# Engine queues reordered in a fused attention and mixture-of-experts kernel, with the x sums on VectorE, weight maxima spread by transposition, and the next batch's theta ahead of the output projection

## What was changed

The change does these things.

- On TensorE, theta of batch i+1 is issued in turn i, ahead of batch i-2's output projection, and the spreading of a weight maximum moves behind that projection. The variance over partitions becomes one matmul with two columns in place of two accumulating matmuls with one. The maxima are spread by a transpose in place of a matmul with the identity. In the expert stage the spreading in unit 3 comes after the first two down products.
- The sums of blocks of x move from GpSimd to VectorE for batches 2, 3 and 4 (5 to 7 were there).
- On GpSimd, the inverse deviation for the second layernorm comes after all of the low halves of the weight sums, where it stood between them.
- On ScalarE, the high blocks of the weights move from the end of turns 2 and 5 to between the exponentials of turns 3 and 6; the copy of the attention output (tx) moves ahead of the high halves of x and of the weight sums.
- On VectorE, the reading of the router's logits moves ahead of the scaling of raw weights, and the search for a raw weight's maximum behind the statistics of the attention output.
- The drain's order changes on TensorE, ScalarE and VectorE; there the first up product of unit 0 is issued after the attention of the last batch, and the third products of unit 0 and the first of unit 1 come ahead of a transposition of x.

```diff
@@ -175,9 +175,9 @@
...
         sth = sb("sth", [P, 6])
-        mvh = sb("mvh", [P, 2])
+        mvh = sb("mvh", [P, 3])
+        dh2 = mvh[:, 2:3]
         muh = sb("muh", [P, 1])
-        dh2 = sb("dh2", [P, 1])
         veh = sb("veh", [P, 1])
@@ -191,7 +191,7 @@
...
         ps_mu = bank[7][:, 0:1]
-        ps_var = bank[7][:, 1:2]
+        ps_var = bank[7][:, 1:3]
         ps_router = bank[7][:, 16:16 + CT * 2 * E]
@@ -491,12 +491,10 @@
...
 
-            def w_low_sums(n, between=lambda: None):
+            def w_low_sums(n):
                 e, w = n // 3, n % 3
...
                 for n in range(4):
-                    if n == 2:
-                        between()
                     last = nc.gpsimd.tensor_tensor(wfl[e % 2][w][:, WS1 + n], sums_view(e % 2, w)[:, n],
@@ -537,7 +535,7 @@
...
             def turn(i, has):
-                if has(4):
+                if has(4) and i < 6:
                     x_sums(i - 4)
@@ -564,12 +562,16 @@
...
 
-                if i >= 2:
-                    (w_sums, w_low_blocks, w_low_sums)[(i - 2) % 3]((i - 2) // 3, deviation)
+                if i in (2, 5):
+                    w_sums((i - 2) // 3, deviation)
+                if i in (3, 6):
+                    w_low_blocks((i - 3) // 3, deviation)
+                if i in (4, 7):
+                    w_low_sums((i - 4) // 3)
+                    deviation()
 
...
                 inverse_deviation_h(6)
-                x_sums(4)
                 x_low(4)
@@ -666,6 +668,10 @@
...
                 nc.scalar.copy(tg[TX], ps_g[q % 2][:]).then_inc(g1_ready, 1)
+                if q > 0:
+                    first_products_up(q)
+
+            def first_products_up(q):
                 act.wait_ge(u_mm["p1"], q + 1)
@@ -735,7 +741,7 @@
...
                 since(act, var_mm, i - 1)
-                nc.scalar.activation(dh2[:], ps_mu, ACT.Square, bias=mvh[:, 0:1], scale=-1.0)
+                nc.scalar.activation(dh2, ps_mu, ACT.Square, bias=mvh[:, 0:1], scale=-1.0)
                 since(act, z1_done, i - 1)
@@ -763,6 +769,10 @@
...
                                              accum_out=rsum[:, j:j + 1]).then_inc(exp_done, 1)
+                        if j == 1 and i in (3, 6):
+                            w_high_blocks((i - 3) // 3)
+                if has(1):
+                    tx_of(i)
                 if has(2):
@@ -770,12 +780,6 @@
...
                     nc.scalar.activation(wrh, wr_raw[:], ACT.Copy, scale=scale[:, NW:NW + 1]).then_inc(wrh_ready, 1)
-                if i == 3:
-                    w_high_sums(0)
-                if i == 6:
-                    w_high_sums(1)
-                if has(1):
-                    tx_of(i)
                 if has(0):
@@ -789,11 +793,10 @@
...
                     x_copied(i - 3)
+                if i in (3, 6):
+                    w_high_sums((i - 3) // 3)
+                if has(3):
                     x_high(i - 3)
-                if i == 2:
-                    w_high_blocks(0)
-                if i == 5:
-                    w_high_blocks(1)
 
@@ -803,30 +806,31 @@
...
                 tx_of(8)
+                first_products_up(0)
                 x_copied(5)
...
                 route_inhibition(0)
+                route_weights(0)
                 hid_of(9)
-                route_weights(0)
                 gate11(0)
+                high11(0)
                 normalised_2(9)
-                high11(0)
                 x_high_sums(5)
+                gate22(0)
                 x_copied(6)
+                high22(0)
                 x_high(6)
+                gate21(0)
+                gate12(0)
                 normalised_2(10)
-                gate22(0)
+                high21(0)
+                first_products(1)
+                high12(0)
                 x_high_sums(6)
-                high22(0)
                 x_copied(7)
-                gate21(0)
                 x_high(7)
-                high21(0)
-                gate12(0)
-                first_products(1)
                 x_high_sums(7)
-                high12(0)
                 w_high_down(2)
@@ -1071,7 +1075,7 @@
...
                 dve.wait_ge(var_mm, i - 1)
-                nc.vector.tensor_scalar(veh[:], ps_var, LN_EPS, None, ALU.add).then_inc(veh_ready, 1)
+                nc.vector.tensor_scalar(veh[:], ps_var[:, 0:1], ps_var[:, 1:2], LN_EPS, ALU.add, ALU.add).then_inc(veh_ready, 1)
 
@@ -1092,7 +1096,7 @@
...
                 dve.wait_ge(sth_done, i)
-                nc.vector.bn_aggr(mvh[:], sth[:]).then_inc(mvh_ready, 1)
+                nc.vector.bn_aggr(mvh[:, 0:2], sth[:]).then_inc(mvh_ready, 1)
 
@@ -1133,6 +1137,8 @@
...
                     copy_probT(i, 3, has)
+                if has(4) and i >= 6:
+                    x_sums(i - 4)
                 if has(2):
@@ -1147,17 +1153,17 @@
...
                     router_weights_maximum()
-                if i in (1, 4, 7):
-                    weights_maximum((i - 1) // 3)
                 if i == 2:
...
                     statistics_h(i)
+                if has(5):
+                    read_logits(i - 5)
+                if i in (1, 4, 7):
+                    weights_maximum((i - 1) // 3)
                 if i in (2, 5):
...
                     w_in_place((i - 2) // 3)
-                if has(5):
-                    read_logits(i - 5)
                 if has(-1) and i != 0:
@@ -1175,6 +1181,7 @@
...
                 copy_probT(8, 1, has_of(8))
+                x_sums(4)
                 copy_probT(8, 3, has_of(8))
@@ -1184,27 +1191,27 @@
...
                 variance_h(9)
+                route_distances(0)
+                z_second(9)
                 statistics_2(8)
-                z_second(9)
-                route_distances(0)
-                shift_2(9)
                 sum_w(0)
                 hidden11(0)
+                shift_2(9)
                 attention_added(9)
                 x_sums(5)
+                sum_22(0)
                 statistics_2(9)
-                weights_scale(2)
+                sum_21(0)
+                hidden22(0)
                 shift_2(10)
-                w_in_place(2)
-                read_logits(4)
-                sum_22(0)
-                sum_21(0)
-                x_sums(6)
-                hidden22(0)
                 sum_12(0)
...
                 hidden12(0)
+                read_logits(4)
+                x_sums(6)
+                weights_scale(2)
                 sum_u2(1)
+                w_in_place(2)
                 x_sums(7)
@@ -1314,8 +1321,6 @@
...
                 sum_w(q)
-                if q == 2:
-                    route_zone(1)
                 if q == 3:
@@ -1332,6 +1337,7 @@
...
                 if q == 2:
+                    route_zone(1)
                     route_top(M1)
@@ -1388,8 +1394,12 @@
...
                 product(q, 0, "p1", ps_g[q % 2], True, g_mm)
+                if q > 0:
+                    products1_up(q)
+
+            def products1_up(q):
                 if q % 4 == 0:
-                    pe.wait_ge(wl_ready, e * 3 + 2)
+                    pe.wait_ge(wl_ready, q // 4 * 3 + 2)
                 since(pe, u21_ready, q)
@@ -1477,13 +1487,14 @@
...
 
-            def theta_and_phi(i, has):
+            def theta(i):
                 pe.wait_ge(in2_loaded, i * 16 + 16)
-                if has(1):
-                    pe.wait_ge(exp_done, i * TT)
+                since(pe, exp_done, i * TT)
                 for k in range(CT):
...
                 last.then_inc(theta_mm, 1)
+
+            def phi_of(i):
                 pe.wait_ge(in1_ready, i * CT + CT)
@@ -1492,8 +1503,7 @@
...
                 pe.wait_ge(mu_ready, i - 1)
-                nc.tensor.matmul(ps_var, mean_w[:], mvh[:, 1:2], start=True, stop=False)
-                nc.tensor.matmul(ps_var, mean_w[:], dh2[:], start=False, stop=True).then_inc(var_mm, 1)
+                nc.tensor.matmul(ps_var, mean_w[:], mvh[:, 1:3], start=True, stop=True).then_inc(var_mm, 1)
 
@@ -1580,17 +1590,15 @@
...
                 since(pe, w_scaling, 5 * n - 4)
-                nc.tensor.matmul(ps_max(n), am[:, n:n + 1].broadcast_to([P, P]), ident[:], start=True, stop=True) \
-                    .then_inc(am_spread, 1)
+                nc.tensor.transpose(ps_max(n), am[:, n:n + 1].broadcast_to([P, P]), ident[:]).then_inc(am_spread, 1)
 
...
                 pe.wait_ge(wr_am, 1)
-                nc.tensor.matmul(ps_max_router, am[:, NW:NW + 1].broadcast_to([P, P]), ident[:], start=True, stop=True) \
-                    .then_inc(wr_spread, 1)
+                nc.tensor.transpose(ps_max_router, am[:, NW:NW + 1].broadcast_to([P, P]), ident[:]).then_inc(wr_spread, 1)
 
...
                 if has(0):
-                    theta_and_phi(i, has)
+                    phi_of(i)
                 if i == 0:
@@ -1618,10 +1626,12 @@
...
                     spread_router_maximum()
+                if has(-1):
+                    theta(i + 1)
+                if has(2):
+                    attention_out(i, has)
```

(11 more changed lines are left out.)

## The computation

```
# attention block, for each of 8 batches; x and ctx are (8, 256, 512)
x1     = layernorm(x)
theta  = theta_w @ ctx + theta_b          # (512, 128)
phi    = phi_w @ x1 + phi_b               # (128, 512)
p      = softmax(theta @ phi)             # (512, 512)
g      = g_w @ x1 + g_b
t      = p @ g
h      = relu((t - mean(t)) / sqrt(var(t) + eps) * ln_gamma + ln_beta)   # mean, var over all of t
x      = x + tanh(g_xattn) * (out_w @ h + out_b + ctx)
# expert block: 8 experts, hidden width 512, every token through every expert
x2     = layernorm(x)
w      = golden_weights(x2 @ Wr / temperature)
out    = sum over e of w[e] * ((silu(x2 @ Wg[e]) * (x2 @ Wu[e])) @ Wd[e])
x      = x + tanh(g_ffn) * out
```

## Baseline

| what | value |
|---|---|
| time, median of 3 runs | 1099.96 us (1099.84 to 1100.76) |
| the profiled execution's own time | 1100.4 us |
| its span in the profile | 1098.5 us |
| TensorE (PE) busy | 1074.1 us, 98% of the span |
| VectorE (DVE) busy | 642.0 us, 58% |
| GpSimd (POOL) busy | 493.0 us, 45% |
| ScalarE (ACT) busy | 428.7 us, 39% |
| 87 to 112 us: PE busy, granted TensorE clock | 23.07 of 25.00 us, 0.93 |
| 187 to 212 us: PE busy, granted TensorE clock | 22.45 of 25.00 us, 0.98 |
| 280 to 700 us: PE busy, granted TensorE clock | 420.00 of 420.00 us, 1.00 |

### Its profile

The page is one execution under the profiler, slowest core; times in us unless marked ns, Lnnn a source line. Parts: engine busy times, 40 slices in busy tenths (PEclk is TensorE's granted clock), DMA queues, the critical chain, the costliest instruction groups (busy, mean ns, idle before and its releaser), DMA issues.

```text
span 1098.5 us, 13724 instructions
## 1 busy us (share of the span) xinstructions
PE 1074.1 (98%) x5078; PEld 516.2 (47%) x5078; DVE 642.0 (58%) x1108; ACT 428.7 (39%) x637; POOL 493.0 (45%) x460
## 2 busy tenths in 40 slices
PE   9998988899999999999999999999999999999999
PEld 6555554344444444444444444444444444444444
DVE  4878767787645554556455545555555555554444
ACT  4687764444314432433233423333233314432221
POOL 3379884556316631554135522563166316631111
PEclk9999999999999999999999999999999999999999
DMA  6121100111101110001001110111011101100112
GB/s 211 40 90 64 41 18 1 39 39 39 39 1 39 39 39 1 11 29 42 36 1 39 39 39 1 39 39 39 1 39 39 39 1 39 39 1 1 39 38 77
DMA packets 22209, 39.68 MB, mean 36 GB/s; under 512 B 2688, under 2 KB 3584, under 8 KB 22144
## 3 DMA queue, kind: packets, MB, share of 16 engines
q1 hardware_dynamic: 21008, 38.29, 10.5%
q10 hardware_dynamic: 1136, 0.53, 0.2%
HBM read 34.62 MB, written 4.19 MB: 35 GB/s over the span
## 4 chain that ended last, share of the span: by engine, by line
PE 85%; DVE 6%; POOL 3%; issue 2%; ACT 2%; DMA 1%; SPq 0%; DVEq 0%; POOLq 0%; ACTq 0%
PE bank L1376 16%; PE bank L1379 16%; PE bank L1378 16%; PE bank L1449 10%; PE bank L1448 10%; PE bank L1447 10%; PE bank L1525 1%; PE bank L1572 1%; PE bank L1536 1%; POOL xl L461 1%; PE bank L1485 1%; PE bank L1489 1%; PE bank L1514 1%; DMA tiles<-in_ctx_dram 1%; POOL wset L500 1%
## 5 line engine op out<-in xcount | busy, mean ns | idle before, releaser
L1376 PE MATMUL bank<-xh,wset 128*128 128x512 f16 x896 | 340.2, 380 | 7.3 <-DVE tiles L1001 1.9
L1378 PE MATMUL bank<-xl,wset 128*128 128x512 f16 x896 | 340.1, 380 | 0.0
L1379 PE MATMUL bank<-xh,wset 128*128 128x512 f16 x896 | 339.9, 379 | 0.0
L517 POOL TENSOR_TENSOR slot_l<-tiles,slot_h 128x512 f16<-128x512 f32 x128 | 148.2, 1158 | 420.3 <-ACT slot_h L681 420.1
L681 ACT CAST slot_h<-tiles 128x512 f16<-128x512 f32 x128 | 79.1, 618 | 395.6 <-PE bank L1449 164.1
L1447 PE MATMUL bank<-wset,slot_h 128*128 128x512 f16 (+1 forms) x516 | 194.7, 377 | 0.6 <-POOL slot_l L517 0.6
L1448 PE MATMUL bank<-wset,slot_h 128*128 128x512 f16 (+1 forms) x516 | 194.7, 377 | 0.0
L1449 PE MATMUL bank<-wset,slot_l 128*128 128x512 f16 (+1 forms) x516 | 194.7, 377 | 0.0
L1295 DVE SCALAR_TENSOR_TENSOR acc<-bank,coef,acc 128x512 f32<-128x512 f32 x127 | 94.8, 750 | 152.0 <-PE bank L1449 151.1
L1001 DVE TENSOR_TENSOR tiles<-bank,tiles 128x512 f32<-128x512 f32 x160 | 110.3, 689 | 80.6 <-PE bank L1379 43.5
L1004 DVE SCALAR_TENSOR_TENSOR tiles<-bank,h_scale,tiles 128x512 f32<-128x512 f32 x160 | 119.6, 747 | 57.9 <-PE bank L1379 57.3
(11 more groups left out here) (169 smaller groups left out, 1133.9 us busy)
## 6 DMA issues: line engine op xcount, KB each, us to landing
raw<-in_L_ffn_Wg_dram SPq DMA_DIRECT2D x8, 1024.0 KB, 5.2
raw<-in_L_ffn_Wu_dram SPq DMA_DIRECT2D x8, 1024.0 KB, 5.1
raw<-in_L_ffn_Wd_dram SPq DMA_DIRECT2D x8, 1024.0 KB, 5.2
tiles<-in_ctx_dram SPq DMA_DIRECT2D x8, 512.0 KB, 3.6
out_dram<-acc SPq DMA_DIRECT2D x15, 256.0 KB, 2.0
acc<-in_x_dram SPq DMA_DIRECT2D x7, 512.0 KB, 5.9
acc<-in_x_dram ACTq DMA_DIRECT2D x1, 512.0 KB, 4.3
wset<-in_L_xattn_ln_gamma_dram SPq DMA_DIRECT2D x1, 256.0 KB, 3.9
```

The lines of the kernel that those rows point to most:

```text
L517: nc.gpsimd.tensor_tensor(slot_l[:, o], of, slot_h[:, o], ALU.subtract).then_inc(hl_ready, 1)
L1376: nc.tensor.matmul(ps[:], a, xh[:, form_x, k, tok], start=(fresh and k == 0), stop=False, skip_group_check=True)
L1378: nc.tensor.matmul(ps[:], a, xl[:, form_x, k, tok], start=False, stop=False, skip_group_check=True)
L1379: last = nc.tensor.matmul(ps[:], b, xh[:, form_x, k, tok], start=False, stop=(k == 1), skip_group_check=True)
```

## A guess before measuring

The prediction took TensorE, busy 98% of the span, to bound the kernel. Savings of 2.7 + 2 + 3.5 + 1 + 2, about 11 us, gave 1089 us, with 1081 to 1097 in 8 cases of 10.

## On the chip

New time over old: 0.9965, so close to no change.

The changed kernel takes 1096.24 us (median of 8 runs, 1095.10 to 1097.59) against 1100.30 us (8 runs, 1099.18 to 1102.66). The ratio is 0.9965, with a 95% interval of 0.9955 to 0.9974. That is about 4 us or 0.35% faster, where 11 us were forecast.

The account below looks back on a forecast made before the run.

Parts of the forecast that it names:

- TensorE bounds the kernel: Whole kernel: TensorE busy 98% of the span; nearly all its 24 idle us lie in the attention stage and drain.
- Work removed: TensorE: 25 maxima spread by transposition give 2.7 us, mostly in the full expert stage; eight dropped variance matmuls about 2 us.
- Gaps closed: Turn 5: logits read first and theta filling the queue end a 1.93 us wait and slow projection, about 3.5 us back.
- New gaps in the turns: Attention-stage turns: no term in the sum; only the slower case named softmax delays, in turns 3, 6 and 7.
- Theta fills the queue: Turn 5, TensorE: theta fills the queue; with the logits first, this should give back about 3.5 us.
- The x sums on VectorE: Turns 6 and 7: sums leaving GpSimd end VectorE's 1.62 us wait for the inverse deviation; 1 us for both turns.
- the forecast's slower case: Turns 3, 6, 7: x sums and weight copies each delay softmax some 1.7 us; drain stalls cost 5 us: about 1103 us.
- The drain: 2 us: Drain, idle 5.4 us of 25: the new order may win 2 us there and in smaller gaps, or open others.
- the chance for faster: Whole kernel: faster by over 0.2% with chance 0.92; within 0.2% 0.04; slower by more 0.04.

Follow-up runs that it names:

- the work alone: Kernel before, with only the one-matmul variance and the maxima spread by transposition put in, no queue reordered: 1096.83 us, ratio 0.9972.

## Review

### Why the prediction was wrong: the waits that it closed came back elsewhere

The main cause, outright: the kernel became 4 us faster because TensorE has less to do (3.1 us, measured alone, interval 2.0 to 4.2) and because the drain is better ordered (about 2.6 us more, ratio 0.9948 against 0.9972, two small moves in the expert units included; in the traces the drain took 68.6 us with its new order and 70.7 with the work alone). The reordering of the turns gave nothing: with all of it left out the kernel took 1094.61 us against 1096.24 us with it. The forecast of 1089 us had counted 4.5 us for it.

- *TensorE bounds the kernel; time can change by work that goes away or by gaps in the first stage.* Right. From 280 to 700 us TensorE was busy 420.00 of 420.00 us before and after, and 20 of the 24 idle us of before lay in the first 240 us.
- *Work removed: 2.7 us for 25 spreads by transposition, 2 us for eight variance matmuls.* The spreads came as priced: from the first down product to the end of the span 2.2 us are won with the work alone, 2.3 us with the whole change. The variance was counted too high. By the times, the two parts together gave 3.1 us where 4.7 was counted, and 4.7 lies outside the interval; what the first stage gave of it is about 0.9 us where 2.5 was counted. The time that TensorE saved in the turns went in part into its waits: with the work alone, its wait for the logits in turn 6 grew from 1.78 to 2.41 us.
- *Gaps closed: the logits come first and theta fills the queue, which gives back about 3.5 us in turn 5.* This is the step that failed. The mean's wait of 1.93 us did go, and the stretch that held it is 2.2 us shorter. But the wait was only where TensorE met VectorE's queue. With the logits' move alone put into an otherwise unreordered turn, the same scaling and normalising stood in that queue ahead of what TensorE needed next: it waited 1.91 us for the normalised x, right behind theta, with slow matmuls behind the wait again, and the time was 1095.75 us against 1094.61 us without the move. The other half of the 3.5 us, the slow projection behind the wait, was no fixed price: with only TensorE's work taken away the same wait was 1.94 us, and the projection behind it took 1.96 us where it had taken 3.60.
- *New gaps in the turns: nothing in the sum.* The changed kernel has some. Ahead of the stretch in which the logits waited, in turn 5, TensorE waits 2.22 us for VectorE's copy of the transposed softmax, and the scores behind it took 3.30 us in place of 1.88. The logits' move cannot have made this wait, as VectorE reads them 9 us later. Theta's new place makes a part of it: put in by itself beside the earlier logits, it raised this wait from 0.33 to 1.56 us, and theta put back in the changed kernel lowered it to 1.36. In turn 7 the scores wait 2.38 us for ScalarE's copy of theta, behind the cast of 1.90 us that the change put there; with ScalarE's old order this wait is gone.
- *Theta fills the queue.* It was counted as free, since TensorE idles there. But it stands ahead of the projection, and VectorE's addition, the second layernorm's statistics and, in turn 3, the freeing of the raw weights and with it the load of the next x hang on the projection. In turn 3 the addition waited 2.09 us for it, before the change 0.61 us, and that load was issued at 75.6 us, before at 74.4. Put in by itself beside the earlier logits, theta's place made the kernel 3.7 us slower (ratio 1.0002 against 0.9968). In the changed kernel most of this is hidden, because ScalarE now copies the attention output ahead of its cast of 1.90 us, so that the mean is ready in time; with ScalarE's old order put back, the kernel took 1100.63 us, the whole gain lost. Two of the change's moves cancel each other.
- *The x sums on VectorE: 1 us.* Not seen: with two batches' sums back on GpSimd the kernel took 1095.97 us, the same ratio of 0.9965, with intervals that could hide 1 us. The forecast had itself said that the sums cost VectorE about as much as the wait that they end, so nothing stood behind the 1 us. In turn 6 the wait is 2.15 us with the sums on GpSimd, and the sums take 1.8 us on VectorE. Nor did they, ahead of the row maxima, hold up the softmax at a net cost of 1.7 us a turn, as the forecast's slower case had it.
- *The drain: 2 us.* Right in size, which is partly luck, as the 2 us were a guess at a part of the idle time; that other gaps might open was said. The largest gap of before, 4.35 us ahead of the transposition of x, shrank to 1.07 us, and a new one of 4.57 us for the logits stands 11 us behind it, again with TensorE's clock down after it. Both gaps changed in every kernel with the new drain and in none with the old one. A better place for those logits was not tried.
- The range, 1081 to 1097 us, holds the time at its upper end, and the chance for faster was right; the sum was not, since it added closed gaps as if each were on a path of its own.

What stays open: by which of their moves the turns lose the 1.6 us between 1096.24 and 1094.61 us, and whether they lose it at all. The intervals overlap, and undoing the place of the inverse deviation, of the x sums or of theta changed nothing that can be told from the noise.

### What to carry to other kernels

When TensorE waits for an instruction that stands late in another engine's queue, moving that instruction forward may be worth only the time until the next operand that comes from the same queue, which here was nothing: add up the queue's work to that operand before counting the wait as a gain. Work put into a gap of the fullest engine is not free if what it is put ahead of releases other engines; ask who waits for the instruction that it delays. Work taken off an engine in a stretch where it is full was the safe part of this change, and such a part should be measured alone, so that the rest has to show its own worth. A matmul that ran at the lower clock behind a wait is not a gain to be counted with the wait, unless other executions show it too.

### What the runs showed of the hardware

A wait of TensorE of about 2 us was sometimes followed by the lower clock and sometimes not, and its length did not decide it. A wait of 1.93 us for the logits had a projection of 3.60 us behind it before the change; with only TensorE's work taken away, a wait of 1.94 us at the same place had one of 1.96 us. Windows of the changed kernel (stretch, its length, then busy time of PE, PEld, DVE, ACT and POOL, the granted clock as a share of 2.4 GHz, DMA share, GB/s), behind its wait of 2.22 us in turn 5 and around its wait of 2.38 us in turn 7:

```profile
97.00:100.50 3.50, 3.50 (x7) 1.69 (x6) 2.66 (x4) 2.08 (x6) 3.50 (x5) 0.56 0.00 0
...
134.00:138.00 4.00, 2.48 (x11) 1.50 (x12) 3.14 (x5) 3.36 (x7) 4.00 (x6) 1.00 0.39 134
```

The same stretches with the inverse deviation put back between the low halves, where the waits were 1.83 and 2.37 us:

```profile
97.00:100.50 3.50, 3.50 (x11) 1.59 (x10) 2.59 (x6) 1.45 (x4) 3.42 (x6) 1.00 0.00 0
...
134.00:138.00 4.00, 3.72 (x9) 1.99 (x10) 2.10 (x4) 2.07 (x4) 4.00 (x5) 0.63 0.78 260
```

Means of 0.56 and 0.63 say that a good part of the stretch ran at the lower level, 1.2 GHz; each time four matmul records that take 1.88 us at the upper one took 3.0 to 3.3 us. So such an event is worth 1.1 to 1.4 us here, and 1.7 us with the 3.60 us of before, about the size of the differences that single undos were meant to show. With the x sums put back on GpSimd the wait of turn 5 was 2.29 us, longer than the changed kernel's 2.22, and the scores behind it took 1.88 us.

Four x sums of VectorE took 0.41 to 0.43 us each when GpSimd was idle and 0.88 to 1.37 us beside GpSimd's subtractions, and GpSimd's own instructions stretched with them. In the drain of the changed kernel, first on VectorE, then on GpSimd:

```profile
187.41 0.41 DVE L953 TENSOR_TENSOR wset<-wset 128x256 f32<-128x256 f32 x1
...
193.66 1.22 DVE L953 TENSOR_TENSOR wset<-wset 128x256 f32<-128x256 f32 x1
194.80 1.37 DVE L954 TENSOR_TENSOR wset<-wset 128x256 f32<-128x256 f32 x1
```

```profile
192.47 3.42 POOL L515 TENSOR_TENSOR slot_l<-tiles,slot_h 128x512 f16<-128x512 f32 x2
...
201.65 1.15 POOL L515 TENSOR_TENSOR slot_l<-tiles,slot_h 128x512 f16<-128x512 f32 x1
```

Two low halves, in a stretch in which VectorE first scaled the raw weights and then began the sums, took 3.42 us on GpSimd where one alone takes 1.15. The Trainium skill, "SBUF — State Buffer", section "Who interferes with whom", says that a VectorE instruction with both inputs in SBUF contends with a GpSimd instruction that reads SBUF. The trace agrees for these instructions, which are of that kind: each slowed the other. It does not for another pair of that kind: in turn 6, beside GpSimd's TENSOR_SCALAR of two 128x512 tiles (118.40 to 120.64 us), three of the four sums still took 0.41 us each. So a duration taken where the other engine is idle can be far below what the same instruction takes beside it; the slow sums, 4.6 us for four, are those behind which VectorE reads the logits for which TensorE waits 4.57 us in the drain.
